# Four graph layers on one core: every engine's stages in a newly searched order

### Which function is being tuned?

```python
h = jnp.maximum(_layernorm(x, axis=-1), 0.0)
x = x + _L0_gnn_ref(h, W, a, adj)          # one head: softmax(leaky(s_i + s_j), masked) @ (h W), then leaky
h = jnp.maximum(_layernorm(x, axis=-1), 0.0)
x = x + _L1_gnn_ref(h, adj, Wq, Wk, Wv, Wo)  # 8 heads: softmax(q k^T / sqrt(32), masked) @ v, relu, @ Wo
h = jnp.maximum(_layernorm(x, axis=-1), 0.0)
x = x + _L2_gnn_ref(adj, h, W1, ..., W2, ...)  # two GAT layers: 4 heads of 128 with elu, then 1 head
h = jnp.maximum(_layernorm(x, axis=-1), 0.0)
x = x + _L3_gnn_ref(h, adj, w_src, w_dst, b)   # one head, its values are h itself
```

### What was edited?

All planned times, the spare transposes, and what one stage waits for.

All of `TIMES`, `START` and `OWN` get new numbers, and with them the sequences, the counts that the semaphores wait for and the banks. The numbers of `TIMES` grow by about 5 to 8, nearly alike. In the period `dt` (GpSimd opens the diagonal of the transposed mask) moves behind `rs1` and `nm1`, and `dn` goes from 578.05 to 592.67, beside `sb2b` at 594.05; `dn` now asks for all eight `z1_` stages and not just the last by name. At the start the numbers of `OWN[0]` that matter (read by position) are: `col0` 410.63 to 204.03 beside `st0` 318.29 to 310.95 on DVE, so `col0` now goes first; on POOL `masks` 384.0 to 335.25 with `rs0` 366.91 to 344.96 and `nm0` 370.18 to 389.65; on PE `mt` 444.3 to 387.5 with `hT0` 400.17 to 439.21, so the mask's transposes go first, while `rw0` (453.38 to 474.04) now follows `mt` and `hT0` of graph 1 (464.89, 471.9). On POOL `vs` of graph 1 was at 506.64 behind `masks` of graph 2 at 504.17; it is now at 516.25 ahead of it, at 517.85.

```diff
         TIMES = {
-            "PE": (("hT0", 440.17), ("pj0", 452.33), ("mt", 452.97), ("rw0", 453.46), ("ou0", 461.51),
+            "PE": (("hT0", 445.62), ("pj0", 458.89), ("mt", 459.55), ("rw0", 460.67), ("ou0", 468.22),
...
-            "POOL": (("rs0", 428.54), ("nm0", 436.58), ("masks", 440.7), ("dt", 456.08), ("vs", 459.52),
-                ("rs1", 465.0), ("nm1", 465.02), ("sc0", 483.59), ("sc1", 483.77), ("sc2", 488.71), ("sc3", 489.14),
-                ("sc4", 493.91), ("sc5", 494.21), ("sc6", 501.24), ("sc7", 501.24), ("rs2", 513.58), ("nm2", 513.6),
-                ("b2", 540.4), ("sc2_1", 553.37), ("sc2_0", 565.35), ("dn", 578.05), ("sb2b", 587.27),
-                ("rs3", 602.1), ("sb3b", 620.71)),
+            "POOL": (("rs0", 436.74), ("nm0", 444.31), ("masks", 449.48), ("vs", 466.75), ("rs1", 472.2),
+                ("nm1", 472.22), ("dt", 472.82), ("sc0", 490.79), ("sc1", 490.79), ("sc2", 496.02), ("sc3", 496.46),
+                ("sc4", 501.06), ("sc5", 501.21), ("sc7", 508.59), ("sc6", 508.64), ("rs2", 520.96), ("nm2", 520.98),
+                ("b2", 547.63), ("sc2_1", 560.82), ("sc2_0", 571.44), ("dn", 592.67), ("sb2b", 594.05),
+                ("rs3", 607.78), ("sb3b", 627.34)),
...
-        START = (0.0, 38.38, 77.3, 115.92, 154.1, 193.01, 231.45, 270.05, 308.72, 347.24, 385.85, 424.45, 463.05,
+        START = (0.0, 38.37, 77.31, 115.94, 154.14, 193.08, 231.5, 270.1, 308.75, 347.22, 385.83, 424.43, 463.02,
...
         SPARE_TURNS = {
-            ("hT0", 0): 50, ("pj0", 0): 11, ("hT0", 1): 4, ("ou0", 1): 15, ("hT1", 0): 9, ("tz0", 0): 9, ("tz1", 0): 3,
-            ("tz2b", 29): 4, ("ou3", 29): 3, ("pj3", 30): 15, ("tz2_0", 31): 6, ("tz3b", 30): 5, ("rw4", 31): 33,
-           
+            ("mt", 0): 46, ("hT0", 0): 11, ("rw0", 1): 4, ("ou0", 1): 8, ("hT1", 0): 9, ("tz1", 0): 5, ("tz2", 0): 7,
+            ("hT1", 2): 3, ("ou3", 29): 3, ("pj3", 30): 14, ("tz2b", 31): 12, ("rw4", 31): 4, ("tz3b", 31): 12,
         }
...
                 elif name == "dn":
-                    pool.wait_ge(dve_steps[s], at["z1_7", g])
+                    for h in range(HEADS1):
+                        pool.wait_ge(dve_steps[s], at[f"z1_{h}", g])
                     open_diagonal(s, mask_n[s])
```

More of the change, by code:

```diff
@@ L120, in four_graph_layers @@
         TIMES = {
[27 rows of a table removed]
-        }
-        START = (0.0, 38.38, 77.3, 115.92, 154.1, 193.01, 231.45, 270.05, 308.72, 347.24, 385.85, 424.45, 463.05,
-            501.6, 540.19, 578.74, 617.34, 655.98, 694.51, 733.07, 771.7, 810.23, 848.84, 887.42, 925.9, 964.69,
-            1002.97, 1041.6, 1080.07, 1118.39, 1157.13, 1195.77)
[27 rows of a table added]
+        }
+        START = (0.0, 38.37, 77.31, 115.94, 154.14, 193.08, 231.5, 270.1, 308.75, 347.22, 385.83, 424.43, 463.02,
+            501.55, 540.12, 578.65, 617.25, 655.88, 694.38, 732.92, 771.55, 810.05, 848.64, 887.23, 925.69, 964.45,
+            1002.73, 1041.38, 1079.86, 1118.16, 1156.86, 1195.46)
         OWN = {
[123 rows of a table removed]
[125 rows of a table added]
         }
         SPARE_TURNS = {
-            ("hT0", 0): 50, ("pj0", 0): 11, ("hT0", 1): 4, ("ou0", 1): 15, ("hT1", 0): 9, ("tz0", 0): 9, ("tz1", 0): 3,
-            ("tz2b", 29): 4, ("ou3", 29): 3, ("pj3", 30): 15, ("tz2_0", 31): 6, ("tz3b", 30): 5, ("rw4", 31): 33,
+            ("mt", 0): 46, ("hT0", 0): 11, ("rw0", 1): 4, ("ou0", 1): 8, ("hT1", 0): 9, ("tz1", 0): 5, ("tz2", 0): 7,
+            ("hT1", 2): 3, ("ou3", 29): 3, ("pj3", 30): 14, ("tz2b", 31): 12, ("rw4", 31): 4, ("tz3b", 31): 12,
         }
```

### What does the profiler show before the change?

How to read it: one execution, slowest core, us unless ns; L and a number is a source line. 1 busy time by engine, 2 the same in 40 slices (tenths; PEclk the granted TensorE clock), 3 DMA queues, 4 the chain that set the end, 5 groups by cost and what they waited for, 6 DMA issues and landing times.

```text
span 1265.9 us, 26610 instructions
## 1 busy us (share of the span) xinstructions
PE 1234.8 (98%) x8295; PEld 1022.5 (81%) x8295; DVE 996.0 (79%) x4024; ACT 1011.6 (80%) x2785; POOL 914.4 (72%) x1870
## 2 busy tenths in 40 slices
PE   7899999999999999999999999999999999999987
PEld 6677888888888888888888888888888887888775
DVE  3577788787888788888778888888888877888865
ACT  3798787888888888888888888888888887878852
POOL 6677777868778778777777877877877778676641
PEclk9999999999999999999999999999999999999999
DMA  6001111110111110111111011110001120100000
GB/s 212 1 26 35 35 43 43 43 28 17 43 43 43 43 35 18 34 43 43 43 43 24 20 43 43 43 43 26 10 35 43 35 67 10 34 27 19 17 26 34
DMA packets 43580, 47.84 MB, mean 38 GB/s; under 512 B 11184, under 2 KB 38960, under 8 KB 43440
## 3 DMA queue, kind: packets, MB, share of 16 engines
q1 hardware_dynamic: 43440, 46.15, 12.7%
HBM read 37.62 MB, written 8.52 MB: 36 GB/s over the span
## 4 chain that ended last, share of the span: by engine, by line
PE 82%; DVE 7%; ACT 5%; POOL 3%; issue 1%; DMA 1%; DVEq 0%; ACTq 0%; POOLq 0%
PE ps L565 13%; PE ps L577 12%; PE ps L630 8%; PE ps L695 8%; PE ps L686 8%; PE ps L586 7%; PE ps L672 7%; PE ps L643 5%; PE ps L659 4%; PE ps L622 4%; PE ps L608 4%; PE ps L571 2%; DVE z L862 2%; ACT z L797 2%; POOL z L494 1%
## 5 line engine op out<-in xcount | busy, mean ns | idle before, releaser
L494 POOL TENSOR_SCALAR z<-z,rec 128x256 f32<-128x256 f32 x768 | 360.4, 489 | 137.0 <-DVE rec L941 122.1
L797 ACT ACTIVATE z<-z,neg_max 128x256 f32<-128x256 f32 x512 | 253.3, 499 | 32.2 <-DVE neg_max L930 31.8
L565 PE MATMUL ps<-ident,z 128*128 128x128 f32 x1792 | 237.3, 274 | 3.6 <-POOL z L494 2.6
L565 PEld LDWEIGHTS ps<-ident,z 128*128 128x128 f32 x1792 | 205.1, 141 | 26.7 <-POOL z L494 4.3
L930 DVE CUSTOM_DVE_ANT_0 z<-ps,mask_n 128x256 f32<-128x256 f32 x512 | 185.4, 417 | 50.8 <-PE ps L643 46.4
L862 DVE CUSTOM_DVE_ANT_0 z<-pT,mask_t 128x256 f32<-128x256 f32 x256 | 147.3, 632 | 2.6 <-DMA pT<-passing 2.6
L784 ACT ACTIVATE pT<-ps 128x1024 f32<-128x1024 f32 x128 | 129.6, 1017 | 24.5 <-PE ps L659 12.6
L791 ACT ACTIVATE z<-z,neg_max 128x256 f32<-128x256 f32 x256 | 126.4, 498 | 0.7
L586 PE MATMUL ps<-val,pT 128*128 128x259 f32 x512 | 123.1, 384 | 2.9 <-ACT pT L809 2.9
L672 PE MATMUL ps<-w_sb,hT 128*128 128x260 f32 x512 | 123.1, 384 | 1.5 <-ACT hT L746 1.3
L695 PE MATMUL ps<-w_sb,pT 128*128 128x258 f32 x512 | 118.8, 385 | 3.0 <-DVE pT L975 2.8
(11 more groups left out here) (88 smaller groups left out, 2643.4 us busy)
## 6 DMA issues: line engine op xcount, KB each, us to landing
pT<-passing SPq DMA_DIRECT2D x32, 512.0 KB, 4.6
x_in<-in_x SPq DMA_DIRECT2D x32, 256.0 KB, 5.1
qkT<-in_adj SPq DMA_DIRECT2D x32, 256.0 KB, 2.7
out<-x_run SPq DMA_DIRECT2D x32, 256.0 KB, 4.2
w_sb<-in_L_gnn_W SPq DMA_DIRECT2D x3, 256.0 KB, 6.3
w_sb<-in_L_gnn_W SPq DMA_DIRECT2D x1, 512.0 KB, 8.0
passing<-cols SPq DMA_DIRECT2D x32, 4.0 KB, 2.1
pT<-in_L_gnn_a SPq DMA_DIRECT2D x2, 128.0 KB, 5.2
```

The source lines that it names most:

```text
L494: made = op.tensor_scalar(z[s][:, h % 4, t, :], z[s][:, h % 4, t, :], factor(h, t), 0.0, ALU.mult, ALU.add)
L565: done = tr(halves(b)[:, m, t * P:(t + 1) * P], z[s][:, h % 4, t, m * P:(m + 1) * P], ident[:])
L797: made = fn(z[s][:, h % 4, t, :], z[s][:, h % 4, t, :], ACT.Exp, scale=-1.0, bias=neg_max1[s][:, h, t:t + 1], accum_out=sum1[s][:, h, t:t ...
```

### How long did it take before?

| | us |
|---|---|
| median of 3 runs | 1269.2 (1267.56 to 1269.25) |
| the profiled execution's own time | 1267.8 |
| its span in the profile | 1265.9 |
| PE busy | 1234.8 (98%), 8295 matmuls |
| PE weight loads (PEld, beside PE) | 1022.5 (81%) |
| DVE busy | 996.0 (79%) |
| ACT busy | 1011.6 (80%) |
| POOL busy | 914.4 (72%) |
| mean granted TensorE clock | 0.998 of full |

### Did it help?

About level: a run takes 0.27% more time than it did.

The changed kernel took 1271.81 us (median of 20 executions, 1269.07 to 1274.27), the kernel before 1268.93 us (20 executions). The ratio is 1.0027, with a 95% interval from 1.0020 to 1.0033: slower by a little more than a quarter of a per cent.

A forecast was written before the change was run, and what follows sets the result against it. The prediction took TensorE to bound the kernel nearly everywhere. It summed +2.3 for the start, -1 for what follows, 0 for the steady part and -2 for the rest and drain to -0.7 us: 1268.5 us, from 1264.0 to 1272.8 us.

The forecast's parts named there:

- The steady order is almost the old one: 0 within 1 us.: Steady part: the order is almost the old one, shifted by 5 to 8 us throughout, so 0 within 1 us.
- +2.3 us for the start.: Start: weight columns now precede graph 0's statistics, so the first projection comes at about 14.4 us instead of 12.07 us.
- -1 us for what follows at once.: Just behind the start: graph 1's scaling no longer stands behind a mask, which gives back 1 us.
- -2 us for the rest and the drain.: Next 60 us and last three graphs: better orders win 2 us of some 20 us of holes.
- The way to the other side: Drain gives nothing and the late first projection passes down the ramp whole: 1272.5 us, slower by 0.26%.

The follow-up runs named there:

- the last two experiments: From the changed kernel: dt put right behind vs on GpSimd for graphs 5 to 26, 1267.37 us; separately, graph 2's whole chain through layer 0 put back, 1269.58 us.

### Why was the prediction wrong?

The forecast was 1268.5 us, no change that matters; it came to 1271.81 us against 1268.93 us, slower by 0.27%. The time lay in the range, the direction did not.

**The main cause.** The largest single loss is one stage of GpSimd in the steady part. `dt`, which opens the diagonal of the transposed mask, used to run before the row scaling `vs`; the new order has it behind `rs1` and `nm1`, the normalised rows of layer 1, and right ahead of the scores `sb3b` of the last layer. There it takes 1.08 us, the scores end 1.2 us later than without it, and TensorE, whose order is fixed, waits inside the four transposes of those scores: 0.91 us instead of 0.60 us. With `dt` alone put 6 us of planned time earlier, for graphs 5 to 26, the kernel took 1267.37 us, ratio 0.9994 (0.9985 to 1.0003) to the kernel before. The ratio of the change was 1.0027, so this one place is worth 0.33%, or 4.2 us (with an uncertainty of about 1.4 us), more than the whole outcome. The period agrees: about 37.7 us a graph with the change, 37.5 us with `dt` put back, 37.4 us before.

**"The steady order is almost the old one: 0 within 1 us."** This is the step that failed: the term of the steady part was put at nothing, and it is about +2.8 us. That all planned times had moved by nearly the same amount was taken for sameness, though the diff shows `dt` moving past three stages. And the 5.2 us that TensorE was idle in 1,100 us were read as the bound of what can be won; they also say that TensorE is kept busy by a fit of other engines' ends, which a new order can lose in every graph. Where the two traces are compared at equal amounts of TensorE work, the changed kernel's lag behind the old grew by 2.8 us between 160 and 960 us of work; with `dt` back it falls by 1.5 us. So the new steady order is otherwise a little better than the old, by these traces.

**"+2.3 us for the start."** Right in mechanism, and nearly in size: the statistics now wait behind the weight columns, and the first projection started at 14.06 us, not at 12.07 us (14.4 us was forecast). The columns were begun at 7.62 us, not at 8.38 us, and the way from the normalised rows to the projection took 1.27 us, not the 0.8 us that was left for it. With the columns put back alone it started at 12.04 us and the kernel took 1269.34 us, ratio 1.0003: the start costs 0.24%, 3.0 us, by the medians. By the traces it is 2.2 us, and by the executions at full clock 1.8 us. What the medians have beyond that fits a fall of the clock, which the prediction had not thought of: in a trace of the new start TensorE waited 1.60 us ahead of the first graph's transposes, the clock fell to 1.2 GHz, and the first projection took 3.78 us instead of 1.98 us.

**"-1 us for what follows at once."** Wrong. The start was passed on to the end, and the fill added a loss that the prediction had as part of a gain: graph 2 passed through layer 0 later in five small steps (its sum behind another graph's values on TensorE, its eviction later on ScalarE, 3.7 us of weight columns ahead of its statistics on VectorE, and two orders on GpSimd), and TensorE stood 1.8 us ahead of its transposes at 81.8 us. With all five put back the wait was gone and the kernel took 1269.58 us, ratio 1.0009, 2.3 us less than the change. With only those weight columns (`col2`, of the third layer) put back it took 1270.33 us and the wait stayed, in two parts of 0.58 and 0.70 us.

**"-2 us for the rest and the drain."** The end gives more: from 960 us of work to the last matmul the changed kernel makes up 5.4 us in the two traces, of which 1.5 us are the lower clock in the trace of the kernel before, so some 3.9 us are the order's. This gain was read from the traces and not put to a run by itself.

**The sum.** The three losses are 3.0 + 4.2 + 2.3 = 9.5 us by their single runs, and 2.9 us are left in the medians. The traces show about 5.4 us given back, by the end (3.9 us) and the rest of the steady order (1.5 us); the other 1.2 us lie within the uncertainty of the three runs and of the clock. The way to the other side named 1272.5 us, near the time that came, but this is luck: its own terms, a start 2.3 us late and a drain that gives nothing, lead from 1269.2 us to 1271.5 us only, and in truth the drain gave and the steady part took.

**A repair that failed.** The other way to give the transposes time, to put them behind two other stages on TensorE, took the wait away and made the kernel 1294.35 us, ratio 1.0200: on ScalarE their exponential stands ahead of stages which TensorE needs soon, and ScalarE stood 1.96 us for it. The period went to 38.72 us.

### What carries over to other kernels?

Where one engine is busy for 99.5% of a steady part, a new order can win next to nothing there and can lose in every period; go through the diff for each stage that changes its neighbours, on the idle engines too, and ask which stage of the full engine waits for what now stands behind it. A hole in the fill reaches the end when the full engine has no slack behind it, and it can cost more than its length if the clock falls behind it. To find such losses, don't compare busy time, which draws a wait inside a group as work; line up the same amount of work in both traces, and watch where the lag grows. A late input is repaired at its source: moving its consumer back also moves all that queues behind the consumer's result.

### What did the runs show of the hardware?

GpSimd's operations have no fixed duration. These are the means of `dt`'s operation over the stretch from 200 to 1000 us, in the kernel before, the changed one, and the one with `dt` moved (busy us, mean ns of one):

```profile
L487 POOL TENSOR_SCALAR_AFFINE_SELECT mask_t<-mask_t 128x128 bf16<-128x128 bf16 x42 | 11.4, 293 | 0.0
```

```profile
L488 POOL TENSOR_SCALAR_AFFINE_SELECT mask_t<-mask_t 128x128 bf16<-128x128 bf16 x42 | 21.6, 534 | 0.0
```

```profile
L490 POOL TENSOR_SCALAR_AFFINE_SELECT mask_t<-mask_t 128x128 bf16<-128x128 bf16 x42 | 18.8, 467 | 0.0
```

In its new place it runs beside VectorE's masked scores, such as this one of the changed kernel, which read two arrays of SBUF:

```profile
601.88 0.63 DVE L864 CUSTOM_DVE_ANT_0 z<-pT,mask_t 128x256 f32<-128x256 f32 x1
```

The Trainium skill, in the GPSIMD Engine Reference, section 1 (Specifications), says that GpSimd shares its SBUF interfaces with VectorE, with contention where VectorE's instructions have two SBUF inputs. The 534 ns against 293 ns agree with it; no run here took VectorE's operation away from beside it.

The granted clock moves single executions by nearly as much as the whole outcome. In the trace of the kernel before TensorE waited 2.60 us in the drain, and the clock fell to the lower of its two levels, 1.2 GHz, for a while behind it; the second group of rows is the same projection in the changed kernel, behind a shorter wait, at full clock:

```profile
1224.62 5.23 PE L695 MATMUL ps<-w_sb,pT 128*128 128x258 f32 x16 [2.60 <-DVE pT L975]
```

```profile
1224.99 3.73 PE L697 MATMUL ps<-w_sb,pT 128*128 128x258 f32 x16 [1.02 <-DVE pT L977]
```

The stretch from 1225 to 1230 us has a granted clock of 0.73 in the first and of 1.00 in the second:

```profile
1225.00:1230.00 5.00, 5.00 (x19) 4.07 (x19) 0.89 (x5) 2.21 (x10) 4.16 (x10) 0.73 0.16 54
```

```profile
1225.00:1230.00 5.00, 5.00 (x23) 4.37 (x24) 4.86 (x20) 3.79 (x12) 0.00 (x0) 1.00 0.00 2
```

Of 23 executions of the kernel before beside the last two experiments, those with a mean clock of 1.000 took 1266.9 to 1268.1 us and those with 0.998 or 0.999 took 1269.4 to 1270.2 us. So the profiled pair, 1267.8 us at 0.998 and 1269.7 us at 1.000, shows a smaller difference than the 2.9 us of the medians, and 1.5 us of the drain's apparent gain is the slower projection above.

The clock is not the cause of the loss as a whole: at a mean clock of 1.000 the changed kernel took 1269.1 to 1269.7 us (3 executions), and the kernel before 1266.2 to 1268.1 us (22 executions beside the experiments). But 12 of the 20 executions of the changed kernel had 0.996 or 0.997, and these took 1271.5 to 1274.3 us, while none of the 44 of the kernel before beside the experiments was below 0.998. The traces show places where the new order can lose it. In the execution with `dt` moved, whose first 80 us have the order of the changed kernel, the clock fell behind the hole, where it did not in the changed kernel's own trace; here is the stage behind the hole, first without and then with the fall:

```profile
82.65 1.89 PE L579 MATMUL ps<-wo_sb,hT 128*128 128x256 f32 x8
```

```profile
82.01 1.00 PE L612 MATMUL ps<-ident,val 128*128 128x128 f32 x4 [1.81 <-POOL val L519]
82.85 2.75 PE L581 MATMUL ps<-wo_sb,hT 128*128 128x256 f32 x8
```

And at the start of the run with graph 2's chain put back, which has the weight columns first as the changed kernel has, with the granted clock of the stretch from 15 to 20 us at 0.50:

```profile
12.40 1.10 PE L614 MATMUL ps<-ident,val 128*128 128x128 f32 x4 [1.60 <-POOL val L521]
14.28 3.78 PE L583 MATMUL ps<-w_sb,hT 128*128 128x258 f32 x8 [0.78 <-ACT hT L752]
```

So the same wait is followed by the lower clock in one execution and not in another, and costs about 1.8 us more when it is. Where the clock fell in the executions without a trace isn't recorded, so how much of the outcome of the medians lies there stays open.
